# Graph attention layer, node phase: the 20 extra columns of the node product replaced by a bound from 32 stored columns and Gram row sums

**Trace summary.** How to read it: one execution, slowest core, us unless ns; L and a number is a source line. 1 busy time by engine, 2 the same in 40 slices (tenths; PEclk the granted TensorE clock), 3 DMA queues, 4 the chain that set the end, 5 groups by cost and what they waited for, 6 DMA issues and landing times.

```text
span 999.8 us, 17029 instructions
## 1 busy us (share of the span) xinstructions
PE 976.1 (98%) x4776; PEld 473.9 (47%) x4776; DVE 797.9 (80%) x1753; ACT 878.6 (88%) x1582; POOL 203.6 (20%) x263
## 2 busy tenths in 40 slices
PE   8999999999999999999999999999999999999992
PEld 6876454444444444444444444444444444444441
DVE  6999999888787878788787878797887878787945
ACT  6899998989897989889897989899888989899972
POOL 0210221222221222222222212222122222121000
PEclk9999999999999999999999999999999999999997
DMA  9963999999999999999998999999999999997000
GB/s 212 227 110 65 199 214 212 175 198 169 168 169 183 168 191 151 184 151 184 166 170 165 169 192 165 182 153 182 159 188 157 168 166 170 202 155 141 1 22 24
DMA packets 157523, 160.66 MB, mean 161 GB/s; under 512 B 5391, under 2 KB 153358, under 8 KB 157454
## 3 DMA queue, kind: packets, MB, share of 16 engines
q0 software_dynamic: 135168, 134.23, 83.5%
q1 hardware_dynamic: 21950, 25.30, 8.9%
q10 hardware_dynamic: 336, 0.39, 0.1%
HBM read 285.73 MB, written 8.39 MB: 294 GB/s over the span
## 4 chain that ended last, share of the span: by engine, by line
PE 93%; DVE 3%; ACT 2%; SPq 1%; DMA 1%; issue 1%; ACTq 0%; DVEq 0%
PE psum L724 84%; PE psum L655 5%; PE psum L740 1%; PE psum L643 1%; ACT ms L505 1%; DVE mT L1009 1%; DMA xz<-in_x 1%; DVE gbuf L975 1%; PE psum L696 0%; ACT gbuf L484 0%; DVE raw L989 0%; SPq L328 0%; DVE xz L1250 0%; SPq L324 0%; DVE junk_v L1208 0%
## 5 line engine op out<-in xcount | busy, mean ns | idle before, releaser
L724 PE MATMUL psum<-gbuf,ms 128*128 128x512 f16 x4032 | 873.2, 379 | 0.3 <-ACT ms L505 0.3
L505 ACT ACTIVATE ms<-mT,s 128x512 bf16<-128x512 bf16 x1024 | 672.6, 712 | 62.0 <-PE psum L724 19.5
L724 PEld LDWEIGHTS psum<-gbuf,ms 128*128 128x128 bf16 x4032 | 393.0, 98 | 476.0 <-DVE gbuf L975 3.6
L1009 DVE STREAM_TRANSPOSE mT<-xz 128x2048 uint32<-128x2048 uint32 x62 | 143.3, 2311 | 96.4 <-ACT ms L505 92.4
L386 POOL DMA_DIRECT2D raw<-in_adj x132 | 123.4, 942 | 362.8 <-DVE mT L1009 335.1
L1009 DVE STREAM_TRANSPOSE mT<-raw 128x2048 uint32<-128x2048 uint32 x66 | 152.3, 2309 | 5.9 <-ACT ms L505 1.8
L386 POOL DMA_DIRECT2D xz<-in_adj x124 | 79.3, 645 | 337.4 <-DVE mT L1009 307.4
L989 DVE TENSOR_SCALAR raw<-raw 128x8192 bf16<-128x8192 bf16 x32 | 73.2, 2286 | 3.9 <-issue 1.9
L989 DVE TENSOR_SCALAR xz<-xz 128x8192 bf16<-128x8192 bf16 x31 | 70.4, 2271 | 0.0
L655 PE MATMUL psum<-wg,gbuf 128*128 128x276 f32 x256 | 65.7, 398 | 2.3 <-ACT gbuf L443 1.0
L655 PEld LDWEIGHTS psum<-wg,gbuf 128*128 128x128 f32 x256 | 45.8, 189 | 12.5 <-ACT gbuf L443 1.5
(11 more groups left out here) (162 smaller groups left out, 489.4 us busy)
## 6 DMA issues: line engine op xcount, KB each, us to landing
raw<-in_adj POOLq DMA_DIRECT2D x132, 512.0 KB, 9.2
xz<-in_adj POOLq DMA_DIRECT2D x124, 512.0 KB, 9.1
xz<-in_x SPq DMA_DIRECT2D x16, 512.0 KB, 3.6
out_rows<-xz SPq DMA_DIRECT2D x15, 512.0 KB, 3.7
xz<-in_x SPq DMA_DIRECT2D x28, 256.0 KB, 12.9
xz<-in_x SPq DMA_DIRECT2D x4, 128.0 KB, 2.8
out_rows<-xz SPq DMA_DIRECT2D x4, 128.0 KB, 2.3
xz<-in_x ACTq DMA_DIRECT2D x4, 64.0 KB, 3.2
```

The costliest lines, as they stand in the source:

```text
L505: act.activation(ms[:, (u % 2) * UT + j, :], src, ACT.Copy, scale=factor[:, u * UT + j:u * UT + j + 1]).then_inc(scaled, 1)
L724: i = pe.matmul(acc[b][k][:, :], ms[:, t % SLOTS, k * P:(k + 1) * P], g[:, t, :, :].rearrange("p s d -> p (s d)"), start=(t == 0), stop=(t ...
L1009: dve.transpose(mT[u % 2][:, :, :, :], src[:, u % 2]).then_inc(transposed, 1)
```

**Old kernel.**

| what | value |
|---|---|
| median of three runs | 1001.25 us (1001.21 to 1002.19) |
| profiled execution, its own time | 1001.51 us |
| its span in the trace | 999.8 us |
| PE, ACT, DVE busy | 976.1, 878.6, 797.9 us |
| granted TensorE clock, mean | 0.993 |
| chain that ended last, the large product L724 | 84% of the span |
| the same, node product L655 and transposes L643 | 5% and 1% |

**Computes.**

```python
h0 = relu(layernorm(x))                       # 8192 x 256
logx = logmap0(h0)                            # acosh(h0[:, 0]) * h0[:, 1:] / |h0[:, 1:]|
Wx  = logx[:, 1:] @ W_gcn                     # 255 x 255
h_in = logmap0(proj(expmap0([0, Wx])))        # direction of Wx, length at least acosh(1 + 1e-7)
h   = h_in @ W_att                            # 256 x 256
e   = h @ a_att[:D] + (h @ a_att[D:]).T
att = softmax(where(adj > 0, e, -9e15), axis=1)
emb = proj(elu(att @ h))
out = x + expmap0(sigmoid(logmap0(emb)))
```

**Patch.** The node product computes 256 columns (`F0:Z1`) and no z columns. `zb` is now the sum of absolute values of the last 32 columns of the stored product in SBUF, taken for a chunk of eight tiles at once after each fourth pair. Since these columns are z times 32 attention columns, the bound needs the size of those columns: TensorE makes their 32 x 32 Gram matrix behind pair 7, VectorE takes absolute values, TensorE sums its rows behind pair 11, VectorE takes the largest, ScalarE its root at pair 19, and VectorE corrects `limit` at pair 20. The product waits for the copy only.

```diff
--- before.py
+++ after.py
@@ -34,7 +34,7 @@
 EXP_MASK = 0x7F800000
 WIDE_T = 32.0
 WIDE_NORM = 1024.0
-ZB = 20
+ZB = 32
 Z_SAFE = 1.02 * math.sqrt(ZB) * ACOSH_MIN
 MASK_FILL = -2.0 ** 53
 INVERSE_BITS = float((254 + 14) << 23)
@@ -167,7 +167,8 @@
         hTp = acc[0][0:2]
         zp = [psum[:, 2:4, :], psum[:, 4:6, :]]
         a2b = acc[1][1][:, 0:D]
-        Z0, F0, Z1 = D - 1 - ZB, D - 1, 2 * D - 1
+        F0, Z1 = D - 1, 2 * D - 1
+        gram = wgT[0:ZB, 0, 0:ZB]
         wide_turn, wide_top = acc[1][0:2]
 
 
@@ -196,6 +197,10 @@
         z_bounded = sem("z_bounded")
         w_squared = sem("w_squared")
         w_summed = sem("w_summed")
+        gram_set = sem("gram_set")
+        gram_summed = sem("gram_summed")
+        gram_bound = sem("gram_bound")
+        gram_root = sem("gram_root")
         kappa_ready = sem("kappa_ready")
         kappa2_ready = sem("kappa2_ready")
         v_step = sem("v_step")
@@ -453,6 +458,8 @@
                 if n == 19:
                     act.wait_ge(kappa2_ready, 1)
                     act.activation(kappa, sc[:, 13:14], ACT.Sqrt, scale=1.01).then_inc(kappa_ready, 1)
+                    act.wait_ge(gram_bound, 1)
+                    act.activation(sc[0:4, 23:24], sc[0:4, 22:23], ACT.Sqrt, scale=Z_SAFE * Z_SAFE).then_inc(gram_root, 1)
                     act.wait_ge(var_ready, 1)
                     act.activation(sd, tmp64, ACT.Sqrt).then_inc(sd_ready, 1)
                     act.wait_ge(h_squared, squares(AP, False))
@@ -633,7 +640,14 @@
                 pe.wait_ge(w_squared, 2)
                 for h in range(DH):
                     i = pe.matmul(pm[:, 0:D], ones_b, w_squares[:, h, :], start=(h == 0), stop=(h == DH - 1))
+                for h in range(DH):
+                    i = pe.matmul(pm[0:ZB, D:D + ZB], wa[:, h, D - ZB:D], wa[:, h, D - ZB:D],
+                                  start=(h == 0), stop=(h == DH - 1))
                 i.then_inc(w_summed, 1)
+
+            def gram_sums():
+                pe.wait_ge(gram_set, 2)
+                pe.matmul(pm2[0:4, D:D + ZB], ones[0:ZB, 0:4], gram, start=True, stop=True).then_inc(gram_summed, 1)
 
             def turn(n):
                 pe.wait_ge(h_ready, 2 * n + 2)
@@ -647,12 +661,11 @@
             def mult(n, ahead=None):
                 pe.wait_ge(hT_copied, n + 1)
                 after(pe, z_copied, n - 1)
-                after(pe, z_bounded, n - 1)
                 for e in range(2):
                     if e == 1 and ahead is not None:
                         turn(ahead)
                     for h in range(DH):
-                        i = pe.matmul(zp[n % 2][:, e, Z0:Z1], hT[n % 2][:, h, e, :], wg[:, h, Z0:Z1],
+                        i = pe.matmul(zp[n % 2][:, e, F0:Z1], hT[n % 2][:, h, e, :], wg[:, h, F0:Z1],
                                       start=(h == 0), stop=(h == DH - 1))
                 i.then_inc(z_multiplied, 1)
 
@@ -683,6 +696,8 @@
                 mult(n, ahead=1 if n == 0 else None)
                 if n == 7:
                     column_norms()
+                if n == 11:
+                    gram_sums()
                 if n == 25:
                     cross(1)
 
@@ -709,7 +724,6 @@
                     if first:
                         if t == 0:
                             pe.wait_ge(z_copied, PAIRS - 1)
-                            pe.wait_ge(z_bounded, PAIRS - 1)
                         if t == 3:
                             cross(2)
                         if t == 4:
@@ -830,10 +844,23 @@
             def column_bound():
                 dve.wait_ge(w_summed, 1)
                 dve.tensor_reduce(sc[:, 13:14], pm[:, 1:D], AX.X, ALU.max).then_inc(kappa2_ready, 1)
+                dve.tensor_scalar(gram, pm[0:ZB, D:D + ZB], -1.0, None, ALU.mult).then_inc(gram_set, 1)
+                dve.wait_ge(gram_set, 1)
+                dve.tensor_tensor(gram, gram, pm[0:ZB, D:D + ZB], ALU.max).then_inc(gram_set, 1)
                 step(dve.tensor_scalar(limit, ident[0:4, 2:3], WIDE_NORM - WIDE_T, WIDE_T, ALU.mult, ALU.add))
-                step.go(dve.scalar_tensor_tensor(out=limit, in0=ident[0:4, 3:4], scalar=-(WIDE_T + Z_SAFE), in1=limit,
+                step.go(dve.scalar_tensor_tensor(out=limit, in0=ident[0:4, 3:4], scalar=-WIDE_T, in1=limit,
                                                  op0=ALU.mult, op1=ALU.add))
 
+
+            def gram_top():
+                dve.wait_ge(gram_summed, 1)
+                step(dve.tensor_reduce(sc[0:4, 22:23], pm2[0:4, D:D + ZB], AX.X, ALU.max))
+                dve.tensor_scalar(sc[0:4, 22:23], sc[0:4, 22:23], NORM_FLOOR2, None, ALU.max).then_inc(gram_bound, 1)
+
+            def smallest_norm():
+                dve.wait_ge(gram_root, 1)
+                step(dve.tensor_scalar(sc[0:4, 23:24], sc[0:4, 23:24], ident[0:4, 3:4], -1.0, ALU.mult, ALU.mult))
+                step(dve.tensor_tensor(limit, limit, sc[0:4, 23:24], ALU.add))
 
             own = Chain(dve, v_chunk, 0)
 
@@ -868,7 +895,11 @@
                 dve.wait_ge(z_multiplied, n + 1)
                 dve.tensor_scalar(xz_t[:, 2 * n:2 * n + 2, :], zp[n % 2][:, :, F0:Z1], 1.0, None, ALU.mult)\
                    .then_inc(z_copied, 1)
-                dve.tensor_reduce(zb[:, 2 * n:2 * n + 2], zp[n % 2][:, :, Z0:F0], AX.X, ALU.add,
+
+            def z_bounds(c):
+                cols = slice(c * CT, (c + 1) * CT)
+                dve.wait_ge(z_copied, (c + 1) * CP)
+                dve.tensor_reduce(zb[:, cols], xz_t[:, cols, D - ZB:D], AX.X, ALU.add,
                                   apply_absolute_value=True).then_inc(z_bounded, 1)
 
             def h_square(n):
@@ -908,7 +939,7 @@
 
             def angles(cs, part):
                 dve.wait_ge(z_copied, cs.stop // 2)
-                dve.wait_ge(z_bounded, cs.stop // 2)
+                dve.wait_ge(z_bounded, cs.stop // CT)
                 step.go(dve.scalar_tensor_tensor(out=ntv[:, cs], in0=r_[:, cs], scalar=-1.0, in1=xz_t[:, cs, 0],
                                                  op0=ALU.mult, op1=ALU.mult))
                 dve.tensor_tensor(tv[:, cs], r_[:, cs], xz_t[:, cs, 0], ALU.mult).then_inc(tv_ready, 1)
@@ -1051,14 +1082,20 @@
                                 times(c)
                 if n + 2 < PAIRS:
                     h_square(n + 2)
+                if n % CP == CP - 1:
+                    z_bounds(n // CP)
                 if n == 5:
                     square_weights()
                 if n == 9:
                     column_bound()
+                if n == 13:
+                    gram_top()
                 if n == 17:
                     variance()
                 if n == 19:
                     q_square()
+                if n == 20:
+                    smallest_norm()
                 if n == 21:
                     q_sum()
                     dve.wait_ge(y_root, 1)
```

**Predicted.** TensorE was taken to bound the kernel through the large product's start, with nearly full VectorE limiting the node phase's gain. 1001.25 less 1.2 us gained in VectorE's slack plus 0.3 gave 1000.3 us, range 998.6 to 1001.9.

**Outcome.** Change in run time: -0.14%.

The changed kernel takes 999.82 us (median of 17 runs) beside 1001.21 us for the kernel before in the same sessions: ratio 0.9986, 95% interval 0.9980 to 0.9992, which is 1.4 us. The profiled execution has a span of 998.2 us.

The account below looks back on a forecast made before the run.

Parts of the forecast that it names:

- The price of the columns: Node product on TensorE: 20 of 276 columns less take a pair from 1.86 to 1.73 us, 4.3 us over 32 pairs.
- VectorE holds back more than half: Node phase: VectorE, busy 9.83 and 9.86 of 10 us between 30 and 50 us, lets only 1.2 of 4.3 us through.
- Where the gain would arise: Around 20 to 30 and 50 to 60 us, VectorE slack 1.2 us each: 0.13 us a pair over some nine pairs, 1.2 us.
- The small matmuls: Six Gram and sum matmuls on TensorE in the node phase: about 0.4 us, taken off its 4.3 us.
- The size of VectorE's new work: Node phase: eight reductions, 3.2 us, and Gram steps, about 1.2 us, against 3.5 us returned: VectorE's work grows by 0.9 us.
- The last stretch: Node phase from 60 us on: VectorE again busy almost throughout, a few tenths of a us lost to the last steps.
- The way to the slower side: Added VectorE steps all exposed, with their waits on one another: kernel takes 1002.1 us; chance of slower 0.07.
- The way down: Hardly idle VectorE keeps pace after all: 3 us of TensorE's 4.3 arrive; chance of faster by over 0.2% 0.23.

**Why the prediction was right.**

The main cause of the measured 1.4 us (1001.21 to 999.82 us) is the 20 columns less of the node product, of which VectorE let about half through, and the rest of the change took a part of that back, most of it by the small matmuls that the new bound (Gram matrix and row sums) puts on TensorE and by the correction of the limit on VectorE. Widening the changed kernel's product again to 276 columns cost 2.7 us by the medians (999.82 to 1002.49 us) and 2.04 us in the trace between the copies of pair 2 and pair 31 (67.01 to 69.05 us). Narrowing the product alone in the kernel before gave 2.5 us by the medians and 2.03 us in that stretch (68.43 to 66.40 us). The rest of the change cost 0.6 us of the stretch on either base (67.01 against 66.40 us, 69.05 against 68.43 us). 2.0 less 0.6 is the gain of 1.4 us. By the medians the rest of the change cost 1.2 and 1.3 us; what lies before pair 2 is in this and not in the stretch, and the traces don't isolate it.

- **The price of the columns: right.** The forecast was that the product of a pair falls from 1.86 to 1.73 us, by its share of columns. With the VectorE load taken away the chain showed exactly 1.73 us beside 0.44 us of transposes. The sum over 32 pairs, 4.3 us, was what TensorE could give.
- **VectorE holds back more than half: right in the sum, wrong in the place.** The forecast was that nothing is gained between 30 and 50 us, where VectorE is 9.8 of 10 us busy, and that from 60 us on a few tenths are lost. The runs show nearly the reverse. Between the copies of pairs 2 and 18 (20 to 56 us) the columns brought 1.7 us on either base (37.60 to 35.90 us, 36.91 to 35.23 us), of the 2.1 us that 16 times 0.13 us are. Between pairs 18 and 31 they brought 0.34 and 0.35 us (31.45 to 31.11 us, 31.52 to 31.17 us), of 1.7 us. The copies on the full VectorE did fall behind, 0.4 us between pairs 7 and 15 (18.39 us before, 18.77 us after), but TensorE has two banks and ran ahead of them: from 14 to 58 us the trace of the changed kernel shows no wait of it for VectorE, and it was done with the product of pair 18 0.75 us earlier than before. Its waits for VectorE, 1.0 us, lie behind 60 us, and with Gram bound and reductions out the stretch from pair 18 to pair 31 took 30.15 us, 1.4 us less than before. The forecast took a full VectorE for a stop of TensorE.
- **Where the gain would arise: half right.** The forecast looked for it in the two stretches in which VectorE had 1.2 us of idle time each, 20 to 30 and 50 to 60 us. In the second the copies do gain 1.4 us, between pairs 15 and 18. That is more than three pairs at 0.13 us can give: VectorE had waited there for the products of pairs 17 and 18, which TensorE, gaining pair by pair, now had ready. In the first the columns gave 0.2 us (pairs 2 to 6: 10.13 us with 276 columns in the changed kernel, 9.93 us with 256; 9.80 and 9.55 us in the kernel before), and the rest of the change took it back. VectorE stands idle there for 0.35 us in front of a row square, in the changed kernel and in the three made from it, also in the one without reductions and Gram bound, and not in the kernel before. What makes this gap is open, and as TensorE didn't wait then, it is not shown that it cost anything. Timeline, changed kernel:

```profile
26.41 0.17 DVE L881 SCALAR_TENSOR_TENSOR s<-xz,s 128x8 f32<-128x8 f32 x1
26.93 0.42 DVE L911 SCALAR_TENSOR_TENSOR junk_v<-gbuf 128x255 f32<-128x255 f32 x1 [0.35 <-issue]
```

- **The small matmuls: too cheap, and left out of the sum.** They were put at 0.4 us, taken off TensorE's 4.3 us and not charged to the time. They cost TensorE about 0.6 us: from the transposes of pair 8 to those of pair 14 it took 14.28 us with them and 13.64 us without the Gram bound; in the changed kernel with 276 columns it took 14.75 us, and 14.17 us in the kernel before. That is the size of what the rest of the change cost on either base. Taking out the Gram bound shortened the stretch by 0.93 us, 0.51 us up to pair 18 and 0.42 us behind it. The first part can be the matmuls' or VectorE's (0.6 us of its steps lie there), the second is the root and the correction of the limit (0.41 us of VectorE). Taking out the reductions too (another 2.6 us of VectorE) shortened it by 0.88 us more, since then TensorE's 2.17 us a pair is the floor up to pair 18: 16 pairs are 34.7 us, and pairs 2 to 18 took 35.05 us.
- **The size of VectorE's new work: missed, on the high side.** It was put at 0.9 us more than before, with a reduction at its duration of 0.41 us. The next instruction starts 0.32 us behind it, so eight cost 2.6 us and not 3.2; the Gram steps cost 1.0 us and not 1.2 (the 0.14 us at the lower end of their forecast stands in none of the rows that it named). The removed reductions had been taken start to start (0.11 us), the added ones by duration: the two sides of the sum were not measured alike. The true balance is 0.1 us.
- **The last stretch: missed in its sign.** A loss of a few tenths was forecast behind 60 us; pairs 18 to 31 took 0.41 us less (31.52 to 31.11 us), 0.34 us of it by the columns. The rest of the change nearly cancels there: 13 small reductions less are 1.4 us of VectorE, three large ones more are 1.0 us, and the correction of the limit, 0.4 us, was exposed as forecast (without the Gram bound the stretch took 30.69 us).

The forecast of 1.0 us beside the measured 1.4 us is in part luck: 0.9 us of VectorE work that wasn't there, and a gain denied to the middle of the phase, stood against a last stretch that was not seen as the one that would hold TensorE back. The way to the slower side, VectorE's additions exposed in full, was real for the correction of the limit, but the product's gain was larger than the additions. The way down, 3 us of TensorE's 4.3, needed the load of VectorE to go: with Gram bound and reductions out, the kernel took 998.12 us, 3.1 us under before.

**What to carry to other kernels.**

Where TensorE paces a pipeline and another engine is 98% busy beside it, price a change on both: 20 of 276 columns less were worth 4.3 us on TensorE and 2.0 us in the kernel, and moving the bound elsewhere gave 0.6 us of that back. Don't take a busy stretch for a stretch without gain. With double buffers the first engine can run ahead of the second, so look at the ends of its own work and at its waits: here TensorE gained through the stretch in which VectorE was 98% busy, and waited for it only later. A new bound of a few 32-column matmuls is not free on the pacing engine either: they cost it 0.6 us here. Take durations of added and removed instructions alike, start to start, when an engine's instructions overlap. Fewer and larger reductions only save what the small ones really cost: 32 of 0.11 us start to start against eight of 0.32 us.

**What the hardware showed that was not expected.**

The eight matmuls that join the weights at the start were far slower in the profiled execution of the changed kernel. Groups by line, 0 to 12 us, first before, then after:

```profile
L628 PE MATMUL psum<-gbuf 128*128 128x256 f32 x8 | 2.0, 388 | 0.2 <-DMA gbuf<-in_L_gnn_W_att 0.2
```

```profile
L635 PE MATMUL psum<-gbuf 128*128 128x256 f32 x8 | 3.8, 654 | 0.0
```

The granted clock reads 1.00 in either stretch, the 2.4 GHz level; but the matmuls took 1.7 times as long (654 against 388 ns), though both executions had begun with the same 14 warming transposes at 425 ns. The Trainium skill, "TensorE: Matmul & The Clock Gate", section "What's actually happening", states that how many of the first matmuls run at 1.2 GHz differs from run to run of one kernel. In neither stretch does the granted clock show a lower level, so that the clock was the reason is not shown. There is one profile of each kernel, and the mean was 637 to 654 ns in the changed kernel and the three made from it, 388 and 392 ns in the kernel before and the one made from that. This looks more like an effect of the changed program than like chance, but six profiles don't settle it. Most of the delay was made up: the first copy started 2.25 us later than before, that of pair 2 only 0.31 us later (0.20 to 0.60 us in the three kernels made from the changed one), as in the kernel before VectorE then waited for the next rows of x:

```profile
15.32 1.41 DVE L842 BATCH_NORM_STATS2 gbuf<-xz 128x6 f32<-128x256 f32 x4 [1.81 <-DMA xz<-in_x]
```

In the kernel before with 256 columns these rows came earlier (a wait of 1.29 us), and its pair 2 started 0.62 us before that of the kernel before. So the starts of single profiles differ by up to a microsecond, and what the slow matmuls cost in the medians stays open.
